# A graph layer on one core: 8 rows per partition, adj in 4 MB row tiles, preparation shared with GpSimd

## The chip, the cores and the metric

The kernel runs on one core of a Trainium2 chip. The metric is the device time in microseconds, the median of several runs. All data are float32.

## The reference

x is 8192 x 64 and adj is 8192 x 8192. What is computed, cut to what matters:

```python
h = jnp.maximum(_layernorm(x, axis=-1), 0.0)
Ax = adj @ h
outer = 0.01 * jnp.sum(h * Ax, axis=1, keepdims=True)
return x + (1.0 - 0.1 * h - outer)
```

The kernel uses that the sum over features of h * (adj @ h) is, for a row i, the sum over columns j of adj[i, j] times the product of the rows i and j of h. It computes that Gram matrix h hT on TensorE, block by block, and VectorE multiplies each block with the same block of adj and sums along the columns. So adj, 268 MB, is read once and never multiplied as a matrix.

## The kernel before

**Rows and tiles.** The 8192 rows are cut into 64 row tiles of 128 rows. A row tile (b, r) takes the rows b*512 + p*4 + r for the 128 partitions p, since each partition holds R = 4 neighbouring rows of x. The view of adj is

```python
x_v = x.rearrange("(b p r) d -> p b (r d)", p=P, r=R)
adj_v = adj.rearrange("(b p r) c -> b r p c", p=P, r=R)
```

so in one row tile the rows of neighbouring partitions lie 4 rows (128 KB) apart in memory. adj_rows holds four row tiles (R buffers of 128 x 8192), each loaded in two halves of 4096 columns (HALVES, 2 MB, 16 KB per partition) with a semaphore of its own per half.

**The main loop.** Per row tile there are NG = 4 groups of 2048 columns. TensorE makes one group of the Gram matrix with 8 matmuls (gram_group, L255 to L263: two passes over four banks of 512 columns, since h is split into a high and a low part) into one of the two halves of the PSUM tensor gram. VectorE multiplies it with adj in place and sums (sum_columns, L221, one instruction at L224). The semaphore gram_ready counts groups made, gram_used groups summed. TensorE waits in half_free (L265) until the group two before has been summed. VectorE waits for the half of adj at every second group (sum_row_tile, L229). SP waits in slot_free (L118) until both groups of a half buffer are summed, and then loads the same half for four row tiles later (load, L114).

**The end of the loop.** The last row tile is loaded in pieces, LAST: three of 2048 columns, then 1024, 512 and 512, and VectorE sums it in these pieces (L241 to L244). ScalarE reduces a tile's partial sums to one number per row and adds it to base (finish, L344), then stores four row tiles at a time (store, L353). The last piece is added by VectorE (L250), and the last store follows.

**The weights.** The 128 columns of hT that belong to a row tile are copied by ScalarE into weights (lay_weights, L323), double buffered, a row tile ahead of their use.

**The preparation.** x comes in four quarters (NQ) of 2048 rows. For each quarter VectorE sums the features (L174), subtracts the mean (centre, L175), sums the squares that ScalarE made (half_variance, L180), takes ScalarE's square root to a reciprocal with one Newton step (normalise, L194 to L197), applies it with the maximum (L199), and splits h in two parts per quarter into a masked high part (L208) and the rest (L209), into one of two hilo buffers. TensorE transposes the parts (L288), ScalarE copies them into hT (take_hT, L315). A part's buffer is written again when the part two before has been transposed. Nearly all of that is done before VectorE's first sum. The first group of the Gram matrix is made when three quarters are transposed (L276 to L281). GpSimd makes the identity matrix, and after all splits it computes 1 - 0.1 h and adds it to x, per quarter (L152, L156).

## Time and profile before

| | us |
|---|---|
| median of 3 runs | 649.96 (649.78 to 650.14) |
| the profiled execution: its span | 649.4 |
| VectorE busy in it | 608.5 |
| TensorE matmuls busy in it | 552.2 |
| ScalarE busy in it | 138.1 |
| GpSimd busy in it | 14.5 |

The span runs from the first to the last instruction of the one execution that was profiled; it is the time of that execution that the profile gives, and the runs' median stands 0.56 us above it. An engine is busy while one of its instructions runs; two engines can be busy at once. The DMA row of the page and the DMA share of a window give the mean busy share of the core's 16 DMA engines. In a list of waits the name behind the arrow is what ended the idle time. A packet is one contiguous piece that a DMA engine moves.

### The profile page before, as it was taken

What the parts mean: (1) busy time and instruction counts of PE and PEld (TensorE: products, weight loads), DVE (VectorE), ACT (ScalarE), POOL (GpSimd) and SP (SyncE); (2) the same over time, 40 slices, a digit from 0 to 9 for tenths busy, and PEclk for the clock granted to TensorE, in tenths of its full rate; (3) what the DMA queues carried; (4) which work ended last, traced back from release to release, by engine and by line L of the source; (5) the groups of instructions that cost most, each with busy time, mean ns of one, the idle gap of its engine ahead of it and who ended that gap; (6) DMA issues with size and microseconds to landing.
All of it is one profiled execution on the core that took longest, in us unless ns stands there. A gap on an engine that the chain in (4) does not pass through costs nothing.

```text
span 649.4 us, 7119 instructions
## 1 busy us (share of the span) xinstructions
PE 552.2 (85%) x2112; PEld 375.9 (58%) x2112; DVE 608.5 (94%) x569; ACT 138.1 (21%) x410; POOL 14.5 (2%) x14
## 2 busy tenths in 40 slices
PE   0589999999999999999999998888888888888886
PEld 0466666666666666666666666555555565655554
DVE  7989999999999999999999999899899989989988
ACT  3431221122112211221122112212212112112110
POOL 0071000000000000000000000000000000000000
PEclk9899999999999999999999999999999999999999
DMA  8999999999999999999999999999999999999994
GB/s 329 430 430 424 430 428 427 429 431 428 427 430 428 431 428 427 429 429 429 426 432 428 429 430 426 429 431 427 428 431 428 428 429 428 430 430 427 426 425 186
DMA packets 23572, 272.69 MB, mean 420 GB/s; under 512 B 2576, under 2 KB 6672, under 8 KB 7056
## 3 DMA queue, kind: packets, MB, share of 16 engines
q1 hardware_dynamic: 21120, 270.54, 98.0%
q10 hardware_dynamic: 2448, 2.10, 0.9%
q8 instruction: 2, 0.03, 0.0%
q14 instruction: 2, 0.02, 0.0%
HBM read 270.53 MB, written 2.10 MB: 420 GB/s over the span
## 4 chain that ended last, share of the span: by engine, by line
DMA 37%; PE 30%; DVE 18%; issue 13%; DVEq 1%; ACT 0%; SPq 0%
DMA adj_rows<-adj 36%; PE gram L261 29%; DVE adj_rows L224 14%; DVE h L175 1%; DVE total L174 1%; DVE half_var L180 1%; DVEq L224 1%; DVE h L199 1%; PE gram L288 1%; DMA base<-x 1%; DVE hilo L209 1%; ACT hT L321 0%; DVE hilo L208 0%; DVEq L233 0%; DVEq L236 0%
## 5 line engine op out<-in xcount | busy, mean ns | idle before, releaser
L224 DVE SCALAR_TENSOR_TENSOR adj_rows<-adj_rows,gram 128x2048 f32<-128x2048 f32 (+1 forms) x258 | 576.3, 2269 | 33.2 <-DMA adj_rows<-adj 20.0
L261 PE MATMUL gram<-hT,weights 128*128 128x512 f32 x2048 | 540.6, 406 | 68.0 <-DVE adj_rows L224 58.6
L261 PEld LDWEIGHTS gram<-hT,weights 128*128 128x128 f32 x2048 | 365.0, 188 | 243.2 <-DVE adj_rows L224 123.0
L326 ACT CAST weights<-hT 128x128 fp32r (+1 forms) x64 | 26.9, 421 | 379.4 <-PE gram L261 379.4
L347 ACT ACTIVATE unread<-partial 128x4 f32 (+1 forms) x64 | 13.1, 205 | 98.3 <-DVE adj_rows L224 94.8
L288 PE MATMUL gram<-ident,hilo 128*128 128x128 f32 x64 | 12.1, 367 | 24.3 <-DVE hilo L209 24.3
L327 ACT CAST weights<-hT 64x128 fp32r (+1 forms) x64 | 26.9, 420 | 0.7
L328 ACT CAST weights<-hT 64x128 fp32r (+1 forms) x64 | 26.9, 420 | 0.7
L288 PEld LDWEIGHTS gram<-ident,hilo 128*128 128x128 f32 x64 | 11.0, 194 | 25.0 <-issue 17.6
L351 ACT ACTIVATE base<-base,outer (+1 forms) x64 | 22.3, 349 | 7.9 <-ACT unread L347 0.3
L224 DVE DVE_READ_ACCUMULATOR adj_rows<-adj_rows,gram (+1 forms) x258 | 21.3, 83 | 0.0
L347 ACT ACTIVATION_READ_ACCUMULATOR unread<-partial 128x1 f32 x64 | 12.0, 187 | 0.0
L321 ACT CAST hT<-gram 128x512 fp32r<-128x512 f32 x16 | 8.7, 591 | 7.1 <-PE gram L288 7.1
L156 POOL TENSOR_TENSOR base<-base,h 128x1024 f32<-128x1024 f32 x4 | 9.6, 2392 | 0.3
L174 DVE TENSOR_REDUCE total<-base 128x16 f32<-128x1024 f32 x4 | 4.9, 1214 | 4.3 <-DMA base<-x 4.3
L313 ACT ACTIVATE gram<-h 128x1024 f32<-128x1024 f32 x4 | 4.1, 1027 | 13.8 <-DVE h L175 13.8
L209 DVE TENSOR_TENSOR hilo<-h,hilo 128x512 f32<-128x512 f32 x8 | 5.5, 692 | 0.3
L199 DVE SCALAR_TENSOR_TENSOR h<-h,newton 128x1024 f32<-128x1024 f32 x4 | 4.9, 1225 | 0.1
L175 DVE SCALAR_TENSOR_TENSOR h<-total,base 128x1024 f32<-128x1024 f32 x4 | 4.9, 1224 | 0.1
L152 POOL TENSOR_SCALAR h<-h 128x1024 f32<-128x1024 f32 x4 | 4.2, 1056 | 35.4 <-DVE hilo L209 35.2
L180 DVE TENSOR_REDUCE half_var<-gram 128x16 f32<-128x1024 f32 x4 | 4.9, 1218 | 0.0
L208 DVE TENSOR_SCALAR hilo<-h 128x512 int32<-128x512 int32 x8 | 3.4, 423 | 0.1
(15 smaller groups left out, 8.3 us busy)
## 6 DMA issues: line engine op xcount, KB each, us to landing
adj_rows<-adj SPq DMA_DIRECT2D x126, 2048.0 KB, 29.1
adj_rows<-adj SPq DMA_DIRECT2D x3, 1024.0 KB, 32.4
base<-x SPq DMA_DIRECT2D x4, 512.0 KB, 6.0
out<-base ACTq DMA_DIRECT2D x15, 128.0 KB, 9.2
adj_rows<-adj SPq DMA_DIRECT2D x1, 512.0 KB, 33.2
adj_rows<-adj SPq DMA_DIRECT2D x2, 256.0 KB, 33.0
out<-base ACTq DMA_DIRECT2D x1, 96.0 KB, 4.9
out<-base ACTq DMA_DIRECT2D x1, 32.0 KB, 1.5
```

The source lines that it names most:

```text
L174: chain(nc.vector.reduce_sum(total[:, q, :], x_q, AX.X))
L175: nc.vector.scalar_tensor_tensor(out=h[:, q, :, :], in0=over_features(total[:, q, :]), scalar=1.0 / D, in1=x_q, op0=ALU.mult, op1=ALU.subt ...
L180: summing = nc.vector.reduce_sum(half_var[:, q, :], sq(q), AX.X)
L209: nc.vector.tensor_tensor(lo, h_k, hi, ALU.subtract).then_inc(split, 1)
L224: return nc.vector.scalar_tensor_tensor(out=a, in0=a, scalar=1.0, in1=gram[:, c // GC % 2, c % GC:c % GC + w], op0=ALU.mult, op1=ALU.mult, ...
L261: ins = nc.tensor.matmul(gram[:, g % 2, k * BANK:(k + 1) * BANK], weights[:, r % 2, s, :], hT[:, c:c + BANK], start=(s == 0), stop=(s == 1))
L288: ins = nc.tensor.transpose(bank(n)[:, r * P:(r + 1) * P], rows, ident[:, :])
L326: nc.scalar.copy(weights[:, r % 2, 0, :], rows[:, b, r, :])
L327: nc.scalar.copy(weights[0:D, r % 2, 1, :], rows[D:2 * D, b, r, :])
L328: nc.scalar.copy(weights[D:2 * D, r % 2, 1, :], rows[0:D, b, r, :]).then_inc(weights_ready, 1)
L347: nc.scalar.activation(unread[:, 0:pieces], partial[:, b, r, 0:pieces], ACT.Copy, scale=-R_CONST, accum_out=outer[:, r:r + 1]).then_inc(ou ...
L351: nc.scalar.activation(y, y, ACT.Identity, bias=outer[:, r:r + 1]).then_inc(out_ready, 1)
```

## The change

R becomes 8, so a row tile takes rows b*1024 + p*8 + r, and the rows of neighbouring partitions lie 256 KB apart. adj_rows keeps four buffers (SLOTS). A row tile is loaded by one DMA of 4 MB, 32 KB per partition, and has one semaphore; a buffer is loaded again when all four groups of its tile are summed. The last tile is loaded in five pieces of 4096, 2048, 1024, 512 and 512 columns, and summed in the same pieces as before. out is stored eight row tiles at a time, the last eight in three parts.

In the preparation GpSimd subtracts the mean for two of the four quarters and makes the low part for six of the eight parts. VectorE makes the means for GpSimd, and keeps the other two quarters and the last two parts. The feature sums and the negated reciprocal roots lie in PSUM. ScalarE loads the table of the square root at the start with a dummy. The first group of the Gram matrix is made when two quarters are transposed, and TensorE makes two groups of the next tile before it waits for VectorE in that tile. GpSimd's base additions stay behind its share of the splits.

```diff
...
-    R = 4
+    R = 8
     NB = N // (P * R)
-    HALVES = 2
-    HC = N // HALVES
+    NT = NB * R
+    SLOTS = 4
+    NI = NT // SLOTS
+    RB = R // SLOTS
     GC = 2048
     BANK = 512
     GB = GC // BANK
     NG = N // GC
...
+    RG = SLOTS * NG
     NQ = 4
...
+    NU = NT // 4
...
+    PT = QT // PARTS
+    PU = UQ // PARTS
+    POOL_Q = 2
+    POOL_PARTS = PARTS * (NQ - 1)
+
+    LAST_LOADS = [(0, 2 * GC), (2 * GC, GC), (3 * GC, GC // 2), (3 * GC + GC // 2, GC // 4), (N - GC // 4, GC // 4)]
+    LAST = [(0, GC, 0), (GC, GC, 0)] + [(c, w, i) for i, (c, w) in enumerate(LAST_LOADS) if i > 0]
...
-        def bank(n):
-            return gram[:, 1, n % GB * BANK:(n % GB + 1) * BANK]
 
         def sq(q):
             return gram[:, 0, q % 2 * QT * D:(q % 2 + 1) * QT * D].rearrange("p (t d) -> p t d", d=D)
 
+        def total(q):
+            return gram[:, 1, q * QT:(q + 1) * QT]
+
+        def neg_rstd(q):
+            return gram[:, 1, (NQ + q) * QT:(NQ + q + 1) * QT]
...
+        def half_of(n):
+
+            return 0 if n == 0 else (n + 1) % 2
+
...
-                sp.dma_start(adj_rows[:, r, half * HC:(half + 1) * HC],
-                             adj_v[b, r, :, half * HC:(half + 1) * HC]).then_inc(adj_loaded[r][half], 16)
-
-            def slot_free(b, r, half):
-
-                sp.wait_ge(gram_used, (b - 1) * GPB + (r * NG + (half + 1) * (HC // GC) + 1))
+            def load(b, r):
+                sp.dma_start(adj_rows[:, r % SLOTS, :], adj_v[b, r, :, :]).then_inc(adj_loaded[r % SLOTS], 16)
+
+            def slot_free(b, r):
+
+                rounds = b * RB + (r // SLOTS - 1)
+                k = r % SLOTS
+                sp.wait_ge(gram_used, rounds * RG + (k + 1) * NG)
...
             for r in range(R):
-                for half in range(HALVES):
-                    load(0, r, half)
+                if r >= SLOTS:
+                    slot_free(0, r)
+                load(0, r)
             with sp.Fori(1, NB - 1) as b:
                 for r in range(R):
-                    for half in range(HALVES):
-                        slot_free(b, r, half)
-                        load(b, r, half)
+                    slot_free(b, r)
+                    load(b, r)
...
-                    slot_free(NB - 1, r, half)
-                    load(NB - 1, r, half)
-            for i, (c, w) in enumerate(LAST):
-                if c % HC == 0:
-                    slot_free(NB - 1, R - 1, c // HC)
-                sp.dma_start(adj_rows[:, R - 1, c:c + w],
+                slot_free(NB - 1, r)
+                load(NB - 1, r)
+            slot_free(NB - 1, R - 1)
+            for i, (c, w) in enumerate(LAST_LOADS):
+                sp.dma_start(adj_rows[:, SLOTS - 1, c:c + w],
                              adj_v[NB - 1, R - 1, :, c:c + w]).then_inc(last_loaded[i], 16)
...
+            for q in range(NQ - POOL_Q, NQ):
+                x_q = base[:, q * QB:(q + 1) * QB, :].rearrange("p b (r d) -> p (b r) d", r=R)
+                pool.wait_ge(x_loaded[q], 16)
+                pool.wait_ge(mean_ready, q - (NQ - POOL_Q) + 1)
+                mean_q = mean[:, q - (NQ - POOL_Q), :].unsqueeze(2).to_broadcast([P, QT, D])
+                nc.gpsimd.tensor_tensor(h[:, q, :, :], mean_q, x_q, ALU.subtract).then_inc(pool_centred, 1)
+            for part in range(POOL_PARTS):
+                q, k = part // PARTS, part % PARTS
+                pool.wait_ge(high_ready, part + 1)
+                h_k = h[:, q, k * PT:(k + 1) * PT, :]
+                hi = hilo[:, part % 2, :, 0, :]
+                lo = hilo[:, part % 2, :, 1, :]
+                nc.gpsimd.tensor_tensor(lo, h_k, hi, ALU.subtract).then_inc(pool_split, 1)
+            pool.wait_ge(pool_split, POOL_PARTS)
             for q in range(NQ):
+                if q == NQ - 1:
+                    pool.wait_ge(dve_split, PARTS)
                 nc.gpsimd.tensor_scalar(h[:, q, :, :], h[:, q, :, :], -B_CONST, F_CONST,
                                         ALU.mult, ALU.add).then_inc(decay_ready, 1)
                 pool.wait_ge(decay_ready, q + 1)
...
-                chain(nc.vector.reduce_sum(total[:, q, :], x_q, AX.X))
-                nc.vector.scalar_tensor_tensor(out=h[:, q, :, :], in0=over_features(total[:, q, :]), scalar=1.0 / D,
+                chain(nc.vector.reduce_sum(total(q), x_q, AX.X))
+                nc.vector.scalar_tensor_tensor(out=h[:, q, :, :], in0=over_features(total(q)), scalar=1.0 / D,
                                                in1=x_q, op0=ALU.mult, op1=ALU.subtract).then_inc(centred, 1)
...
+            def mean_for_pool(q):
+                x_q = base[:, q * QB:(q + 1) * QB, :].rearrange("p b (r d) -> p (b r) d", r=R)
+                m = mean[:, q - (NQ - POOL_Q), :]
+                dve.wait_ge(x_loaded[q], 16)
+                chain(nc.vector.reduce_sum(total(q), x_q, AX.X))
+                nc.vector.tensor_single_scalar(m, total(q), 1.0 / D, ALU.mult).then_inc(mean_ready, 1)
...
-                summing = nc.vector.reduce_sum(half_var[:, q, :], sq(q), AX.X)
-                if q < NQ - 1:
-                    chain(summing)
-                else:
-                    summing.then_inc(gram_used, 1)
-                    dve.wait_ge(gram_used, 1)
+                nc.vector.reduce_sum(half_var[:, q, :], sq(q), AX.X).then_inc(squares_summed, 1)
+                dve.wait_ge(squares_summed, q + 1)
...
-                chain(nc.vector.scalar_tensor_tensor(out=h[:, q, :, :], in0=h[:, q, :, :], scalar=0.0,
-                                                     in1=over_features(t), op0=ALU.min, op1=ALU.mult))
-                for k in range(PARTS):
-                    part = q * PARTS + k
-                    if part >= 2:
-                        dve.wait_ge(transposed, PB * (part - 1))
-                    h_k = h[:, q, k * PT:(k + 1) * PT, :]
-                    hi = hilo[:, part % 2, :, 0, :]
-                    lo = hilo[:, part % 2, :, 1, :]
-                    chain(nc.vector.tensor_single_scalar(hi.bitcast(i32), h_k.bitcast(i32), HI_MASK, ALU.bitwise_and))
-                    nc.vector.tensor_tensor(lo, h_k, hi, ALU.subtract).then_inc(split, 1)
...
+                chain(nc.vector.scalar_tensor_tensor(out=neg_rstd(q), in0=t, scalar=1.5, in1=y,
+                                                     op0=ALU.subtract, op1=ALU.mult))
+                nc.vector.scalar_tensor_tensor(out=h[:, q, :, :], in0=h[:, q, :, :], scalar=0.0,
+                                               in1=over_features(neg_rstd(q)), op0=ALU.min,
+                                               op1=ALU.mult).then_inc(normalised, 1)
+
+            def high(part):
+                q, k = part // PARTS, part % PARTS
+                if k == 0:
+                    dve.wait_ge(normalised, q + 1)
+                if part >= 2:
+                    dve.wait_ge(transposed, PU * (part - 1))
+                hi = hilo[:, part % 2, :, 0, :]
+                h_k = h[:, q, k * PT:(k + 1) * PT, :]
+                return nc.vector.tensor_single_scalar(hi.bitcast(i32), h_k.bitcast(i32), HI_MASK, ALU.bitwise_and)
+
+            def split(part):
+                q, k = part // PARTS, part % PARTS
+                chain(high(part))
+                h_k = h[:, q, k * PT:(k + 1) * PT, :]
+                hi = hilo[:, part % 2, :, 0, :]
+                lo = hilo[:, part % 2, :, 1, :]
+                nc.vector.tensor_tensor(lo, h_k, hi, ALU.subtract).then_inc(dve_split, 1)
+
+            nc.vector.memset(warm[:, :], 1.0).then_inc(warm_ready, 1)
             centre(0)
+            mean_for_pool(2)
             centre(1)
+            mean_for_pool(3)
             half_variance(0)
-            for q in range(NQ):
+            half_variance(1)
+            for q in range(NQ - 1):
+                normalise(q)
+                for part in range(q * PARTS, (q + 1) * PARTS):
+                    high(part).then_inc(high_ready, 1)
                 if q + 2 < NQ:
-                    centre(q + 2)
-                if q + 1 < NQ:
-                    half_variance(q + 1)
-                normalise(q)
...
+                    half_variance(q + 2)
+            normalise(NQ - 1)
+            for part in range(POOL_PARTS, PARTS * NQ):
+                split(part)
...
+            dve.wait_ge(adj_loaded[0], 16)
+            sum_group(0, 0, 0, half_of(0))
+            with dve.Fori(0, NI - 1) as i:
+                for k in range(SLOTS):
+                    for g in range(1, NG):
+                        sum_group(i, k, g, half_of(NG + g))
+                    if k + 1 < SLOTS:
+                        dve.wait_ge(adj_loaded[k + 1], i * 16 + 16)
+                        sum_group(i, k + 1, 0, half_of(NG))
+                    else:
+                        dve.wait_ge(adj_loaded[0], i * 16 + 32)
+                        sum_group(i + 1, 0, 0, half_of(NG))
+            for k in range(SLOTS - 1):
+                if k > 0:
+                    dve.wait_ge(adj_loaded[k], NI * 16)
...
-            for i, (c, w) in enumerate(LAST):
-                dve.wait_ge(last_loaded[i], 16)
-                dve.wait_ge(gram_ready, (NB - 1) * GPB + (R - 1) * NG + c // GC + 1)
...
+            for i, (c, w, load) in enumerate(LAST):
+                dve.wait_ge(last_loaded[load], 16)
+                dve.wait_ge(gram_ready, NT * NG - NG + c // GC + 1)
+                sum_columns(SLOTS - 1, half_of(NG + c // GC), c, w, last_partial[:, i:i + 1]).then_inc(gram_used, 1)
+
...
+            def transpose(n):
+                part = n // PU
+                if n % PU == 0:
+                    if part < POOL_PARTS:
+                        pe.wait_ge(pool_split, part + 1)
+                    else:
+                        pe.wait_ge(dve_split, part - POOL_PARTS + 1)
+                if n >= 3:
+                    pe.wait_ge(hT_ready, n - 2)
...
-            pe.wait_ge(hT_ready, NB)
-
...
+            pe.wait_ge(ident_ready, 1)
+            for n in range(2 * UQ):
+                transpose(n)
+            pe.wait_ge(squares_summed, NQ)
+            pe.wait_ge(weights_ready, 1)
+            gram_group(0, 0, half_of(0))
+            for n in range(2 * UQ, NU):
+                transpose(n)
+            pe.wait_ge(gram_used, 1)
+            gram_group(0, 1, half_of(1))
+            pe.wait_ge(hT_ready, NU)
+
+            def rest_and_next(i, k, last):
+                for g in range(2, NG):
+                    half_free(i, k * NG + g)
+                    gram_group(k % 2, g, half_of(NG + g))
+                if not last:
+                    pe.wait_ge(weights_ready, i * SLOTS + (k + 2))
+                    for g in range(2):
+                        half_free(i, (k + 1) * NG + g)
+                        gram_group((k + 1) % 2, g, half_of(NG + g))
+
+            with pe.Fori(0, NI - 1) as i:
+                for k in range(SLOTS):
+                    rest_and_next(i, k, False)
+            for k in range(SLOTS):
+                rest_and_next(NI - 1, k, k == SLOTS - 1)
...
-            for q in range(NQ):
-                act.wait_ge(variance, q + 1)
-                nc.scalar.activation(std[:, q, :], half_var[:, q, :], ACT.Sqrt, scale=2.0).then_inc(std_ready, 1)
-                if q + 2 < NQ:
-                    square(q + 2)
-                if q >= 1:
-                    take_hT(q - 1)
-                if q == 1:
-                    act.wait_ge(hT_ready, 1)
-                    lay_weights(0, 0)
-            take_hT(NQ - 1)
...
+            root(0)
+            square(2)
+            root(1)
+            square(3)
+            take_hT(0)
+            take_hT(1)
+            root(2)
+            take_hT(2)
+            take_hT(3)
+            act.wait_ge(hT_ready, UQ)
+            lay_weights(0, 0)
+            root(3)
+            for n in range(UQ, NU):
+                take_hT(n)
+            act.wait_ge(hT_ready, NU)
+            lay_weights(0, 1)
+
...
-            act.wait_ge(hT_ready, NB)
-            lay_weights(0, 1)
-            for r in range(2, R):
-                act.wait_ge(gram_ready, (r - 1) * NG)
-                lay_weights(0, r)
-                if r == 2:
-                    act.wait_ge(base_ready, NQ)
-                finish(0, r - 2)
...
+            def row_tile(b, r, first=False, last=False):
+
+                if not (first and r == 0) and not (last and r == R - 1):
+                    act.wait_ge(gram_ready, (b * R + r) * NG)
+                    lay_weights(b + (r + 1) // R, (r + 1) % R)
+                if r > 0:
+                    finish(b, r - 1)
+                elif not first:
+                    finish(b - 1, R - 1)
+                    act.wait_ge(out_ready, b * R)
+                    store(b - 1, 0, R)
+
+            for r in range(R):
+                if r == 1:
+                    act.wait_ge(base_ready, 1)
+                row_tile(0, r, first=True)
+            act.wait_ge(base_ready, NQ)
...
```

## Rows read from the trace of the kernel before

**Rows 1.** The page: span, VectorE, DMA share in 40 slices, the load queue.
```profile
span 649.4 us, 7119 instructions
...
PE 552.2 (85%) x2112; PEld 375.9 (58%) x2112; DVE 608.5 (94%) x569; ACT 138.1 (21%) x410; POOL 14.5 (2%) x14
...
DMA  8999999999999999999999999999999999999994
...
q1 hardware_dynamic: 21120, 270.54, 98.0%
```
**Rows 2.** Windows: us, busy PE PEld DVE ACT POOL (instructions), clock, DMA share, GB/s.
```profile
0.00:2.00 2.00, 0.00 (x0) 0.00 (x0) 0.00 (x0) 1.26 (x1) 0.70 (x6) 1.00 0.02 6
...
300.00:400.00 100.00, 90.85 (x346) 61.20 (x345) 97.25 (x87) 20.12 (x64) 0.00 (x0) 1.00 1.01 429
...
610.00:615.00 5.00, 4.55 (x19) 2.91 (x17) 4.55 (x5) 0.00 (x0) 0.00 (x0) 1.00 1.00 421
...
615.00:620.00 5.00, 4.29 (x17) 2.85 (x16) 4.37 (x5) 1.90 (x6) 0.00 (x0) 1.00 1.02 435
```
**Rows 3.** Waits: who waited for whom, us in total, times, longest us.
```profile
DVE adj_rows L224 <- DMA adj_rows<-adj: 20.0, 47, 0.7
...
DVE adj_rows L224 <- PE gram L261: 7.9, 31, 2.6
```
**Rows 4.** Timeline of the end: start us, us, engine, line, operation [idle before].
```profile
618.59 2.29 DVE L224 SCALAR_TENSOR_TENSOR adj_rows<-adj_rows,gram 128x2048 f32<-128x2048 f32 x1 [0.63 <-DMA adj_rows<-adj]
...
633.28 2.29 DVE L224 SCALAR_TENSOR_TENSOR adj_rows<-adj_rows,gram 128x2048 f32<-128x2048 f32 x1 [0.39 <-DMA adj_rows<-adj]
...
642.42 2.29 DVE L224 SCALAR_TENSOR_TENSOR adj_rows<-adj_rows,gram 128x2048 f32<-128x2048 f32 x1
...
644.64 1.22 DVE L224 SCALAR_TENSOR_TENSOR adj_rows<-adj_rows,gram 128x1024 f32<-128x1024 f32 x1
...
647.29 0.23 DVE L250 SCALAR_TENSOR_TENSOR base<-partial,base 128x64 f32<-128x64 f32 x1 [0.21 <-ACT base L351]
...
647.55 0.36 ACTq L354 DMA_DIRECT2D out<-base  x1
```
**Rows 5.** DMA view of 2.7 to 7 us: packets and the queue.
```profile
DMA packets 1345, 1.34 MB, mean 311 GB/s; under 512 B 38, under 2 KB 1345, under 8 KB 1345
...
q1 hardware_dynamic: 1345, 1.34, 94.4%
```
**Rows 6.** DMA view of 108 to 116 us: packets and the queue.
```profile
DMA packets 229, 3.42 MB, mean 428 GB/s; under 512 B 20, under 2 KB 20, under 8 KB 20
...
q1 hardware_dynamic: 229, 3.42, 100.5%
```
**Rows 7.** Timeline of the start: the first four sums and the ninth load.
```profile
36.86 2.29 DVE L224 SCALAR_TENSOR_TENSOR adj_rows<-adj_rows,gram 128x2048 f32<-128x2048 f32 x1 [0.31 <-PE gram L261]
...
43.92 0.08 DVE L224 DVE_READ_ACCUMULATOR adj_rows<-adj_rows,gram  x1
...
44.18 0.34 SPq L115 DMA_DIRECT2D adj_rows<-adj  x1
...
46.32 2.29 DVE L224 SCALAR_TENSOR_TENSOR adj_rows<-adj_rows,gram 128x2048 f32<-128x2048 f32 x1
```
**Rows 8.** Page: groups of the preparation, xcount | busy us, mean ns of one.
```profile
L156 POOL TENSOR_TENSOR base<-base,h 128x1024 f32<-128x1024 f32 x4 | 9.6, 2392 | 0.3
...
L175 DVE SCALAR_TENSOR_TENSOR h<-total,base 128x1024 f32<-128x1024 f32 x4 | 4.9, 1224 | 0.1
...
L209 DVE TENSOR_TENSOR hilo<-h,hilo 128x512 f32<-128x512 f32 x8 | 5.5, 692 | 0.3
...
L152 POOL TENSOR_SCALAR h<-h 128x1024 f32<-128x1024 f32 x4 | 4.2, 1056 | 35.4 <-DVE hilo L209 35.2
...
L208 DVE TENSOR_SCALAR hilo<-h 128x512 int32<-128x512 int32 x8 | 3.4, 423 | 0.1
```
**Rows 9.** DMA view of 647 to 650 us: rate in 40 slots of 75 ns.
```profile
GB/s 0 0 0 0 0 0 0 0 0 0 0 0 0 0 0 0 0 0 3 164 188 79 4 0 0 0 0 0 0 0 0 0 0 0 0 0 0 0 0 0
```

More of the change, by code:

```diff
@@ L36, in gnn_layer @@
     NG = N // GC
-    GPB = NG * R
-    LAST = [(g * GC, GC) for g in range(NG - 1)] + [(N - GC, GC // 2), (N - GC // 2, GC // 4), (N - GC // 4, GC // 4)]
+    RG = SLOTS * NG
     NQ = 4
@@ new lines, in transpose @@
+            def transpose(n):
[7 more added lines that the diff above has]
+                    pe.wait_ge(hT_ready, n - 2)
+                for r in range(4):
+                    rows = hilo[:, part % 2, n % PU * 4 + r, :, :].rearrange("p s d -> p (s d)")
@@ L309, in square, with root, take_hT @@
             def square(q):
[L310 removed]
+                if q < NQ - POOL_Q:
+                    act.wait_ge(centred, q + 1)
+                else:
+                    act.wait_ge(pool_centred, q - (NQ - POOL_Q) + 1)
                 if q >= 2:
[L312 removed]
+                    act.wait_ge(squares_summed, q - 1)
                 nc.scalar.activation(sq(q), h[:, q, :, :], ACT.Square).then_inc(squared, 1)
[L315 to L321 removed]
+            def root(q):
+                act.wait_ge(variance, q + 1)
+                nc.scalar.activation(std[:, q, :], half_var[:, q, :], ACT.Sqrt, scale=2.0).then_inc(std_ready, 1)
+            def take_hT(n):
+                act.wait_ge(transposed, n + 1)
+                b, first = n * 4 // R, n * 4 % R
+                src = bank(n).rearrange("k (r p) -> k p r", r=4)
+                dst = hT[:, b * P * R:(b + 1) * P * R].rearrange("k (p r) -> k p r", r=R)[:, :, first:first + 4]
+                nc.scalar.copy(dst, src).then_inc(hT_ready, 1)
             def lay_weights(b, r):
@@ L377, in _ @@
-            store(NB - 1, end=R - 1)
-            finish(NB - 1, 3, pieces=len(LAST) - 1)
+            def row_tile(b, r, first=False, last=False):
[8 more added lines that the diff above has]
+                    store(b - 1, 0, R)
@@ new lines, in _ @@
+            for r in range(R):
[3 more added lines that the diff above has]
+            act.wait_ge(base_ready, NQ)
+            with act.Fori(1, NB - 1) as b:
+                for r in range(R):
+                    row_tile(b, r)
+            for r in range(R):
+                row_tile(NB - 1, r, last=True)
+                if r == R - SLOTS:
+                    act.wait_ge(out_ready, NT - SLOTS)
+                    store(NB - 1, 0, R - SLOTS)
@@ new lines, in _ @@
+            act.wait_ge(out_ready, NT - 1)
+            store(NB - 1, R - SLOTS, R - 1)
+            act.wait_ge(gram_used, NI * RG + len(LAST) - NG - 1)
+            nc.scalar.activation(unread[:, 0:len(LAST) - 1], last_partial[:, 0:len(LAST) - 1], ACT.Copy,
+                                 scale=-R_CONST, accum_out=outer[:, R - 1:R]).then_inc(outer_ready, 1)
+            act.wait_ge(outer_ready, NT)
+            y = base[:, NB - 1, (R - 1) * D:R * D]
+            nc.scalar.activation(y, y, ACT.Identity, bias=outer[:, R - 1:R]).then_inc(out_ready, 1)
@@ L379, in _ @@
             act.wait_ge(last_ready, 1)
-            store(NB - 1, first=R - 1)
-            act.wait_ge(stored, 16 * (NB + 1))
+            store(NB - 1, R - 1, R)
+            act.wait_ge(stored, 16 * (NB + 2))
 def kernel(x, adj, L0_gnn_t):
```

135 lines of the change are left out of this document (42 added, 93 removed).

## The prediction

> **What bounds the kernel now.** I read the page first: a span of 649.4 us with the DMA row at 9 in almost every slice and VectorE busy 94% [rows 1]. Two resources look full, so I asked for windows. In the middle of the kernel the 16 DMA engines are busy for the whole time, at 429 GB/s, while VectorE has gaps: 97.25 of 100 us [rows 2]. The waits say which one yields: VectorE stands for its data 47 times, 20.0 us in all, and for TensorE only 7.9 us [rows 3]. The timeline of the end shows the pattern: from 618.59 to 633.28 VectorE starts each half row tile (2 MB) the moment it lands, three halves in 14.69 us, 4.90 us a half [rows 4]. So the DMA stream sets the pace from about 2 us, when x starts to arrive (6 GB/s on average up to there), until adj has landed. Only two ends lie outside: what VectorE has still to do after the last landing that it waits for (633.28), 16.1 us to the end of the span, and the start, where the stream must not run dry before VectorE frees the first buffer.
>
> The sum is made against the profiled execution, span 649.4 us. The median of the runs is 649.96; I carry the 0.56 us between them along.
>
> **The stream.** What changes is the number of packets. In a window with x alone, 1345 packets took 94.4% of 16 engines over 4.3 us: 48.3 ns for 1 KB [rows 5]. In a window with adj alone, 229 packets, 20 of them tiny, took 100.5% of 8 us; over the 209 large ones that is 615 ns for 16 KB [rows 6]. The line through both has 37.8 ns per KB and 10.5 ns per packet that doesn't depend on size; leaving the tiny packets out of the first window as well (1307 instead of 1345) gives 12 ns, and charging the 20 tiny ones as packets 9 to 10. I take 10 ns. Packets seem to run back to back, since eight of them at 612 ns fill the 4.90 us of a half tile [rows 4].
>
> With 8 rows per partition a row tile is 4 MB from one issue, 32 KB in one piece per partition where there were two of 16 KB. Per engine and tile that is 8 packets fewer: up to the landing of the 63rd tile 63 x 8 x 10 ns = 5.0 us, and one closing semaphore packet less per tile, some 0.4 us. x comes in 2 KB pieces instead of 1 KB, 64 packets fewer per engine, 0.6 us; the stores of out likewise 60 fewer, 0.5 us. Sum: 6.5 us earlier. The trace has no 32 KB packet, so the bounds are 0 (a long row is cut in two again, or the cost grows with bytes alone) and 8 (12 ns a packet); I take 10 ns because sizes sixteen-fold apart lie on that line.
>
> **The end.** VectorE now waits for the whole 4 MB of a tile, not for its half. The last such wait was for half a tile, after which six groups' worth of sums remained: five full groups from 633.28 to 644.64, 2.27 us each, then the short pieces of the last tile [rows 4]. After the change the same bytes, the second-last tile's last, release four groups instead of two, so two more groups come behind that landing: 2 x 2.27 = 4.55 us later. The last tile is still cut, down to the same 1024, 512 and 512 columns, and the closing work (one small VectorE sum, the store issued at 647.55) is the same. Bounds 4.4 and 4.7, VectorE having been idle before the wait and TensorE holding two groups ready in both.
>
> **The start.** The four buffers hold 16 MB as before, but a buffer comes free only when all four groups of its tile are summed. The stream runs dry after x (64 packets of some 86 ns on each engine from 2.0 us, so 7.5) and four tiles of 9.71 us: at 46.3. From release to first packet took 1.1 us: in this trace the first half was released when the second sum's output ended at 43.92, SP issued at 44.18 [rows 7], and the last store went from an issue at 647.55 to its first bytes in the nineteenth slot of 75 ns from 647.0, 0.8 us [rows 4, 9]. So tile 0 must be done by 45.2. Now it is done at 48.6, 11.75 us after VectorE's first sum at 36.86 [rows 7]. The preparation gives VectorE back two centrings (1.22 each) and six subtractions (0.69 each), 6.6 us, and adds three tiny instructions (0.23 each by the smallest like it, at 647.29), net 5.9 [rows 4, 8]. New in the chain is a wait on GpSimd: part 6 can't be split until part 4 is transposed, and that waits on GpSimd's subtraction, half of its 2.39 us for 1024 columns, 1.2 [rows 8]. I take two of these back, 2.4: first sum at 33.4, tile 0 done at 45.1, no stall. Bounds: tile 0 done at 42.7 gains nothing, since the stream can't be ahead of itself; if all of the gain is lost again, 48.6 and a stall of 3.4 us. From there on four sums of 2.29 take VectorE 9.2, less than the stream's 9.71 a tile, so a stall here isn't followed by another, but it isn't made up either.
>
> Whether the two engines disturb each other I can't read: GpSimd's 2.39 us additions ran beside VectorE's sums, which took 2.29 as always [rows 7, 8], yet those sums read one operand from PSUM. The Trainium skill, "SBUF — State Buffer", section "Who interferes with whom", says that a VectorE instruction with both inputs in SBUF, or in a fast one-input mode, and a GpSimd instruction that reads SBUF exclude each other for a whole instruction. No row here has such a pair at one time. By the row the start costs nothing; by the rule it is the third rival below.
>
> **Other moves, at nothing.** SP has one wait and one issue per tile, and only later loads behind it. GpSimd's four base additions still end long before the store of the first rows; ScalarE needs the first at about 45. The warm-up square root moves a table load into the idle start of ScalarE. Weights are laid a tile ahead as before. If that cover went, TensorE's two groups in advance would be late next.
>
> **Sum.** 649.4 - 6.5 + 4.55 = 647.45, with the 0.56 us 648.0, 0.3% faster. About 0.2%, 1.3 us, is what a measurement of this kernel can tell from no change: 648.7 to 651.3 is no change.
>
> **The rivals.** First, the long row buys nothing: the transfer is cut back into 16 KB, or packets cost by bytes alone, so that for the loads the change doesn't do what it says. Then only x and out save (1.1 us) and the end costs 4.55: 653.4, slower. It decides as soon as less than 4.55 us is saved, 7 ns a packet. For it: no row has a packet above 16 KB. Against: the line through 1 and 16 KB.
>
> Second, the rows of a tile lie 256 KB apart in memory instead of 128 KB. If the 16 engines' reads then meet in memory more often, every packet grows, and 0.3% of 617 us (63 tiles of 9.80) undoes the gain. Two neighbouring windows of this trace stand at 421 and 435 GB/s around the 429 [rows 2]; if the stream ran at the lower one throughout, 1.9% or 12 us more: 660. Against: at 128 KB the engines run at their steady rate with no sign of it. The Trainium skill, "DMA: Bandwidth & Descriptors", section "Latency and other measured facts", has copies lose a few per cent at a pitch of 512 KB and far more above; no run here shows such a pitch yet.
>
> Third, the stream runs dry at the start because preparation is slower than I take it. If VectorE's fast masking instruction (512 columns in 0.42 against 0.69 us for a subtraction) or its subtractions have to wait for GpSimd, each loses up to one GpSimd instruction: the four that split parts 6 and 7 beside the base work 2 x (1.06 + 2.39) = 6.9 us, and some four small steps behind a 1.2 us subtraction 4.8 us [rows 8]. All of it puts tile 0 at 56.8 and the time at 659.6; only a quarter of it already makes 651. That pairs of such instructions exclude each other is the page's rule under the start. It decides from a tile 0 later than 47.2, where the stall has eaten the 1.95 us.
>
> **How the numbers follow.** Forecast 0.56, with its own range 646.6 to 649.8 (savings 5 to 8, stall up to 1.5), three quarters of it faster by over 0.2%. Long rows buy nothing 0.12. Pitch 0.06. Dry start 0.26, a third of it within no change, the rest slower. Faster 0.56 x 0.75 = 0.42; same 0.14 + 0.08 = 0.22; slower 0.12 + 0.06 + 0.18 = 0.36. The range runs from 646.6 to 655: it takes in the short packets and the smaller half of the dry starts, and leaves out the fuller ones, the pitch and a larger saving, about 2 in 10.
>
> **What would show it.** Right: packets of adj of 32 KB, half as many; 9.71 us from landing to landing in the last tiles; the 63rd tile landing near 626.8; seven full groups after it; the DMA row full through 46 us, with tile 0 done by 45. Wrong: two packets per row; landings 9.80 or more apart; a dip in the DMA row between 46 and 58 us with VectorE idle or its small instructions stretched beside GpSimd's.

## The result

The changed kernel takes 659.48 us (median of four runs, 659.03 to 660.92) beside 649.87 us for the kernel before on the same chip: 1.0154 times as long, interval 1.014 to 1.0169. It is slower, and outside the range.

The page of the changed kernel: its span, the DMA row of 40 slices (16.4 us each), the load queue, and three groups of the preparation (count, then busy us, mean ns of one, idle before).

```profile
span 657.6 us, 6695 instructions
...
DMA  9986999999999999999999999999999999999992
GB/s 367 425 358 256 409 439 435 430 433 431 433 431 433 429 433 435 433 430 435 431 433 431 431 435 429 434 429 435 429 435 432 433 433 431 433 431 431 431 418 99
...
q1 hardware_dynamic: 10880, 270.54, 95.9%
...
L185 POOL TENSOR_TENSOR base<-base,h 128x1024 f32<-128x1024 f32 x4 | 10.0, 2511 | 0.3
L176 POOL TENSOR_TENSOR hilo<-h,hilo 128x512 f32<-128x512 f32 x6 | 8.1, 1369 | 9.2 <-DVE hilo L242 9.2
L242 DVE TENSOR_SCALAR hilo<-h 128x512 int32<-128x512 int32 x8 | 7.4, 932 | 0.2
```

Against [rows 1] the load queue has half the packets for the same bytes: rows of 32 KB do go as one packet. But the DMA row, which in the kernel before stands at 9 from the second slice to the last but one, has an 8 and a 6 in the slices from 32.9 to 65.8 us. And the masking instruction of the split, 423 ns in [rows 8], now takes 932 ns on average. The end, from VectorE's timeline (start us, duration us, engine, line, operation, idle before and what ended it):

```profile
617.29 2.29 DVE L271 SCALAR_TENSOR_TENSOR adj_rows<-adj_rows,gram 128x2048 f32<-128x2048 f32 x1 [0.61 <-DMA adj_rows<-adj]
...
627.02 2.29 DVE L271 SCALAR_TENSOR_TENSOR adj_rows<-adj_rows,gram 128x2048 f32<-128x2048 f32 x1 [0.72 <-DMA adj_rows<-adj]
...
636.82 2.29 DVE L271 SCALAR_TENSOR_TENSOR adj_rows<-adj_rows,gram 128x2048 f32<-128x2048 f32 x1 [0.77 <-DMA adj_rows<-adj]
...
652.74 1.22 DVE L271 SCALAR_TENSOR_TENSOR adj_rows<-adj_rows,gram 128x1024 f32<-128x1024 f32 x1
```

Whole tiles land 9.73 and 9.80 us apart, and from the last landing to the first short piece are seven full groups, 15.92 us. In [rows 4] the last landing waited for was at 633.28 and the span ended 16.1 us later; here it is at 636.82 and the span ends 20.8 us later. So of the 8.2 us between the two spans 4.7 are the longer tail, as forecast, and 3.5 a later stream, where one 6.5 us earlier had been forecast: 10.0 us are missing, and they went at the start. Windows of the start (us; busy PE, PEld, DVE, ACT, POOL with instructions; granted clock; DMA share; GB/s):

```profile
40.00:46.00 6.00, 3.80 (x13) 2.98 (x13) 4.21 (x4) 3.01 (x6) 5.66 (x5) 0.50 1.00 431
46.00:48.00 2.00, 2.00 (x8) 1.55 (x8) 0.14 (x1) 0.04 (x1) 1.85 (x1) 0.73 0.19 74
48.00:50.00 2.00, 1.50 (x7) 0.92 (x5) 2.00 (x1) 0.00 (x0) 0.00 (x0) 1.00 0.00 0
...
52.00:54.00 2.00, 1.91 (x9) 1.32 (x8) 1.89 (x3) 1.34 (x3) 0.00 (x0) 1.00 0.00 0
54.00:56.00 2.00, 1.71 (x8) 1.10 (x7) 2.00 (x3) 0.65 (x3) 0.00 (x0) 1.00 0.63 180
```

The stream stops between 46 and 48 us and moves nothing for some eight microseconds. The timeline says why; rows of VectorE (DVE), GpSimd (POOL) and TensorE (PE) from 14 us on:

```profile
13.62 1.90 POOL L169 TENSOR_TENSOR h<-mean,base 128x1024 f32<-128x1024 f32 x1 [1.82 <-DVE mean L212]
14.64 0.91 DVE L218 TENSOR_SCALAR half_var<-half_var 128x16 f32<-128x16 f32 x1
...
16.71 0.17 DVE L218 TENSOR_SCALAR half_var<-half_var 128x16 f32<-128x16 f32 x1
...
19.47 2.60 POOL L176 TENSOR_TENSOR hilo<-h,hilo 128x512 f32<-128x512 f32 x2 [3.95 <-DVE hilo L242]
...
20.89 1.21 DVE L218 TENSOR_SCALAR half_var<-half_var 128x16 f32<-128x16 f32 x1
...
30.07 2.73 POOL L176 TENSOR_TENSOR hilo<-h,hilo 128x512 f32<-128x512 f32 x2 [2.61 <-DVE hilo L242]
...
31.63 1.20 DVE L227 TENSOR_TENSOR newton<-newton,half_var 128x16 f32<-128x16 f32 x1
...
33.08 1.22 DVE L230 SCALAR_TENSOR_TENSOR h<-h,gram 128x1024 f32<-128x1024 f32 x1
...
34.05 2.34 POOL L185 TENSOR_TENSOR base<-base,h 128x1024 f32<-128x1024 f32 x1
34.34 2.34 DVE L242 TENSOR_SCALAR hilo<-h 128x512 int32<-128x512 int32 x1
36.47 1.10 POOL L181 TENSOR_SCALAR h<-h 128x1024 f32<-128x1024 f32 x1
36.71 1.41 DVE L250 TENSOR_TENSOR hilo<-h,hilo 128x512 f32<-128x512 f32 x1
37.66 2.66 POOL L185 TENSOR_TENSOR base<-base,h 128x1024 f32<-128x1024 f32 x1
38.03 2.57 DVE L242 TENSOR_SCALAR hilo<-h 128x512 int32<-128x512 int32 x1
...
38.17 1.97 PE L334 MATMUL gram<-ident,hilo 128*128 128x128 f32 x8 [4.22 <-DVE hilo L250]
...
41.97 2.27 DVE L271 SCALAR_TENSOR_TENSOR adj_rows<-adj_rows,gram 128x2048 f32<-128x2048 f32 x1
...
47.86 2.29 DVE L271 SCALAR_TENSOR_TENSOR adj_rows<-adj_rows,gram 128x2048 f32<-128x2048 f32 x1 [3.61 <-PE gram L315]
...
52.47 2.29 DVE L271 SCALAR_TENSOR_TENSOR adj_rows<-adj_rows,gram 128x2048 f32<-128x2048 f32 x1
```

Read the pairs. GpSimd's base addition runs from 34.05 to 36.39; VectorE's mask, 0.42 us long when alone, "runs" from 34.34 to 36.68 and ends 0.3 us after it. The next pair does the same: 40.32 and 40.60. The subtraction beside the decay multiplication takes 1.41 instead of 0.69, and a scaling of 16 columns 0.91 or 1.21 instead of 0.17: the second of these ends at 22.10, and GpSimd's two subtractions beside it at 22.07. None of these VectorE rows shows an idle time: the stall sits inside the duration, so no list of waits has it. The first sum comes at 41.97, the fourth ends at 54.76, and only then is the first buffer free.

### The profile page after: what moved, and what is told of

It is laid out like the page before. It is cut to its first block, busy times and chain, and to the rows that moved or that the text cites. A ratio compares the mean times of both kernels' runs of the same rounds, so it can differ in the third digit from the quotient of the medians.

```text
span 657.6 us, 6695 instructions
## 1 busy us (share of the span) xinstructions
PE 555.7 (85%) x2112; PEld 377.1 (57%) x2112; DVE 613.3 (93%) x564; ACT 141.9 (22%) x410; POOL 27.0 (4%) x22
## 4 chain that ended last, share of the span: by engine, by line
PE 35%; DVE 29%; issue 24%; DMA 10%; DVEq 1%; POOL 0%; SPq 0%; ACT 0%
PE gram L315 35%; DVE adj_rows L271 25%; DMA adj_rows<-adj 9%; DVEq L271 1%; DVE hilo L242 1%; DMA base<-x 1%; DVE h L230 1%; PE gram L334 1%; DVE half_var L216 1%; DVE gram L211 0%; DVE half_var L218 0%; DVE newton L227 0%; DVE hilo L250 0%; POOL hilo L176 0%; DVE newton L226 0%
## 5 line engine op out<-in xcount | busy, mean ns | idle before, releaser
L391 ACT CAST weights<-hT 64x128 fp32r (+1 forms) x64 | 28.8, 450 | 0.7
L390 ACT CAST weights<-hT 64x128 fp32r (+1 forms) x64 | 28.8, 450 | 0.7
L176 POOL TENSOR_TENSOR hilo<-h,hilo 128x512 f32<-128x512 f32 x6 | 8.1, 1369 | 9.2 <-DVE hilo L242 9.2
L242 DVE TENSOR_SCALAR hilo<-h 128x512 int32<-128x512 int32 x8 | 7.4, 932 | 0.2
L203 DVE TENSOR_REDUCE gram<-base 128x16 f32<-128x1024 f32 x2 | 2.4, 1222 | 3.2 <-DMA base<-x 3.2
L230 DVE SCALAR_TENSOR_TENSOR h<-h,gram 128x1024 f32<-128x1024 f32 x4 | 4.9, 1220 | 0.1
L169 POOL TENSOR_TENSOR h<-mean,base 128x1024 f32<-128x1024 f32 x2 | 3.8, 1900 | 10.2 <-DVE mean L212 10.2
(23 smaller groups left out, 20.8 us busy)
```

The costliest lines, as they stand in the source:

```text
L230: nc.vector.scalar_tensor_tensor(out=h[:, q, :, :], in0=h[:, q, :, :], scalar=0.0, in1=over_features(neg_rstd(q)), op0=ALU.min, op1=ALU.mu ...
L242: return nc.vector.tensor_single_scalar(hi.bitcast(i32), h_k.bitcast(i32), HI_MASK, ALU.bitwise_and)
L390: nc.scalar.copy(weights[0:D, r % 2, 1, :], rows[D:2 * D, b, r, :])
L391: nc.scalar.copy(weights[D:2 * D, r % 2, 1, :], rows[0:D, b, r, :]).then_inc(weights_ready, 1)
```

## The experiments

The theory: at the start VectorE's two-operand and fast one-input instructions stand still while GpSimd runs, above all beside GpSimd's base work, which the change lets begin two splits too early. The rivals: the long rows gain nothing or the wider pitch costs; the sharing of the preparation itself costs, whatever the place of the base work; the tail costs more than counted.

The bracket behind a time is its ratio to the kernel before on the same chip, with the interval. The runs were made on three chips, where the kernel before took 649.96 us (e1 to e4), 650.29 (e5 to e8) and 649.82 (e9, e10); so a difference between runs of two chips is open by up to 0.5 us.

### e1_base_last: GpSimd's base work after VectorE's last split

```diff
             for q in range(NQ):
-                if q == NQ - 1:
+                if q == 0:
                     pool.wait_ge(dve_split, PARTS)
```

> Edit: GpSimd starts its base additions only after VectorE's last split; all else as in the changed kernel. Theory (a VectorE instruction that masks, or that reads two operands from SBUF, waits for a whole GpSimd instruction that reads SBUF): the masks of parts 6 and 7 go from 2.34 and 2.57 back to 0.42 us, the two subtractions from 1.41 to 0.69, so the first sum moves from 41.97 to about 36.5, tile 0 is done near 49, the stream restarts some 5.5 us earlier: 654. Rival (the chain through GpSimd's subtractions is what makes preparation late, the stretched instructions are only slack taken up): first sum stays at 41 to 42, 659.

652.25 us, 1.0037 [1.0023, 1.0051]: 7.2 us of the loss are gone with one condition. VectorE's timeline of this kernel:

```profile
33.74 0.43 DVE L242 TENSOR_SCALAR hilo<-h 128x512 int32<-128x512 int32 x1
34.21 0.69 DVE L250 TENSOR_TENSOR hilo<-h,hilo 128x512 f32<-128x512 f32 x1
...
35.88 2.28 DVE L271 SCALAR_TENSOR_TENSOR adj_rows<-adj_rows,gram 128x2048 f32<-128x2048 f32 x1
40.51 2.29 DVE L271 SCALAR_TENSOR_TENSOR adj_rows<-adj_rows,gram 128x2048 f32<-128x2048 f32 x1 [2.34 <-PE gram L315]
...
45.12 2.29 DVE L271 SCALAR_TENSOR_TENSOR adj_rows<-adj_rows,gram 128x2048 f32<-128x2048 f32 x1
```

Mask and subtraction have their old lengths, and the first sum comes 6.1 us earlier. The second sum follows 4.63 us after the first instead of 5.89, which gives the other 1.3 us: TensorE's granted clock is 1.00 from 40 to 46 us here, and was 0.50 (the lower of its two levels, 1.2 GHz of 2.4) in the changed kernel, where TensorE had stood 4.2 and 2.0 us for VectorE's stretched splits just before. The 16 matmuls before the second sum take 3.92 us here and took 5.19 there. GpSimd's base work now runs from 36.13 to 50.5 us beside VectorE's sums, which keep their 2.29 us. The stream still runs dry, though shorter (same columns as above):

```profile
46.00:48.00 2.00, 1.70 (x8) 1.10 (x7) 2.00 (x3) 0.95 (x4) 1.92 (x2) 1.00 0.13 45
48.00:50.00 2.00, 1.92 (x8) 1.24 (x8) 1.88 (x3) 0.13 (x1) 1.92 (x2) 1.00 0.92 262
```

### e2_splits_on_dve and e3_no_sharing: how much the sharing itself is worth

Both keep GpSimd's base work last, as e1 does. e2 also gives all eight low parts back to VectorE; e3 gives it the whole preparation in the old order, GpSimd keeping the base work alone.

```diff
-    POOL_Q = 2
-    POOL_PARTS = PARTS * (NQ - 1)
+    POOL_Q = 0
+    POOL_PARTS = 0
...
             for q in range(NQ):
-                if q == NQ - 1:
-                    pool.wait_ge(dve_split, PARTS)
+                if q == 0:
+                    pool.wait_ge(dve_split, PARTS * NQ)
```

(The diff is e3's; e2 leaves POOL_Q at 2.)

> Edit: VectorE makes all eight low parts itself; GpSimd keeps two centrings, and its base additions come after the last split. Theory: six subtractions come back to VectorE (some 3.7 us), but no mask, Newton step or half-variance scaling beside a GpSimd subtraction is stretched any more (4 us in the changed kernel), nor beside base work (5.5 us): first sum near 35 to 36, tile 0 done near 47 to 48, 651 to 653, no later than the run with the base work alone put last. Rival (sharing the splits is what saves VectorE time): first sum later than in that run, by up to 3.7 us.

> Edit: preparation all on VectorE, in the order of the kernel before; GpSimd only adds to base after the last split; 4 MB tiles and the rest as changed. Theory: no VectorE instruction stretched, first sum at 36.9 as before, tile 0 done near 48.6, the stream dry for about 3 us where the changed kernel has it dry for 9: 652 to 653. If the stream ran dry for another reason than preparation, it stays dry for 9 us: 659.

652.72 us (1.0045 [1.0028, 1.0062]) and 652.42 us (1.004 [1.0026, 1.0054]): the same as e1 within the intervals. The first sum starts at 36.44 and 36.16, against 35.88 in e1. So sharing the preparation gains 0.3 to 0.6 us at the first sum and nothing at the end. In e1's timeline the 5.9 us that it takes off VectorE go into five small steps stretched beside GpSimd (three scalings and two Newton steps, together 4.7 us longer than alone) and a wait of 1.1 us for the third quarter of x, which the new order wants early; VectorE waits nowhere for GpSimd. It also shows that what is left over the kernel before, 2.5 us, isn't the sharing.

### e4_16k_packets: the changed kernel with each tile in two transfers

Every 4 MB tile is issued as two DMAs of 16 KB a partition; VectorE and SP still go by whole tiles.

```diff
-                sp.dma_start(adj_rows[:, r % SLOTS, :], adj_v[b, r, :, :]).then_inc(adj_loaded[r % SLOTS], 16)
+                for c in (0, N // 2):
+                    sp.dma_start(adj_rows[:, r % SLOTS, c:c + N // 2],
+                                 adj_v[b, r, :, c:c + N // 2]).then_inc(adj_loaded[r % SLOTS], 16)
```

> Edit: each 4 MB tile is loaded by two DMAs of 4096 columns on one semaphore; VectorE still waits for the whole tile; all else as changed. Theory (10 ns a packet don't depend on its size): landings of the last tiles 9.80 us apart instead of 9.72, packets 612 ns, the kernel 5 us later than the changed one: 664.5. If long packets buy nothing: 659.5. If the 256 KB between rows of neighbouring partitions costs anything: packets over 615 ns and landings over 9.85 us apart, later still.

663.9 us, 1.0207 [1.019, 1.0225], 4.4 us above the changed kernel: the long packets do gain. The DMA view from 108 to 116 us of the changed kernel, and then of e4:

```profile
DMA packets 118, 3.44 MB, mean 430 GB/s; under 512 B 13, under 2 KB 13, under 8 KB 13
...
q1 hardware_dynamic: 118, 3.44, 99.6%
```

```profile
DMA packets 227, 3.42 MB, mean 428 GB/s; under 512 B 18, under 2 KB 18, under 8 KB 18
...
q1 hardware_dynamic: 227, 3.42, 100.5%
```

Worked as in the prediction, 105 packets in 0.996 x 16 x 8 us are 1214 ns for 32 KB, and 209 in 1.005 x 16 x 8 us are 615 ns for 16 KB, which is what [rows 6] gave. Two short packets cost 16 ns more than a long one (by the median single packet, 612 ns before and 1214 ns after the change, it is 10). And e4 has the changed kernel's pitch of 256 KB between partitions with the old packet size and the old packet time: the pitch costs nothing. The Trainium skill, "DMA: Bandwidth & Descriptors", section "Latency and other measured facts", puts its loss at 512 KB and above; that size wasn't run here.

### e8_sums_in_sbuf: which instructions the exclusion takes in

In the changed kernel one operand of the centring and of the normalisation lies in PSUM. Here the feature sums and the negated reciprocal roots lie in SBUF, and nothing else changes.

```diff
         def total(q):
-            return gram[:, 1, q * QT:(q + 1) * QT]
+            return total_sb[:, q, :]
...
         def neg_rstd(q):
-            return gram[:, 1, (NQ + q) * QT:(NQ + q + 1) * QT]
+            return neg_sb[:, q, :]
```

> Edit: the changed kernel with the feature sums and the negated reciprocal roots in SBUF instead of PSUM. Theory (only a VectorE instruction with two SBUF operands or in the fast mode waits for GpSimd): the second centring of VectorE, 1.22 us beside GpSimd's centring in the changed kernel, now lasts until that one ends, about 2.1 us; the last normalisation the same beside base work; the first sum 1 to 2 us later than 41.97, 660 to 661.5. Rival (GpSimd slows whatever VectorE does in proportion, by memory traffic): the centring stays at 1.22 us, 659.5.

661.0 us, 1.0177 [1.016, 1.0193]; the first sum starts at 43.03, 1.1 us later than in the changed kernel. Its timeline:

```profile
9.11 1.21 DVE L205 TENSOR_REDUCE total_sb<-base 128x16 f32<-128x1024 f32 x1
9.36 1.90 POOL L171 TENSOR_TENSOR h<-mean,base 128x1024 f32<-128x1024 f32 x1 [7.88 <-DVE mean L214]
10.36 1.98 DVE L206 SCALAR_TENSOR_TENSOR h<-total_sb,base 128x1024 f32<-128x1024 f32 x1
...
33.29 1.97 DVE L232 SCALAR_TENSOR_TENSOR h<-h,neg_sb 128x1024 f32<-128x1024 f32 x1
```

The centring and the normalisation that were 1.22 us beside GpSimd with one operand in PSUM (L230 at 33.08 above) take 1.98 and 1.97 with both in SBUF; the one-input reduction beside the same GpSimd instruction keeps 1.21. The exclusion works the other way too: the GpSimd addition that falls into the second half of the normalisation lasts 3.19 us, where it took 2.34 in the changed kernel. So it isn't traffic in general: it is the kind of operands. That is also why the sums, with one operand in PSUM, were never disturbed in [rows 7].

### e5_first_halves: e3 with the first reload of each buffer in two halves

SP waits for the first two groups of a tile, loads the first half, then waits for the tile.

```diff
+            for k in range(SLOTS):
+                sp.wait_ge(gram_used, k * NG + NG // 2)
+                sp.dma_start(adj_rows[:, k, 0:N // 2], adj_v[0, SLOTS + k, :, 0:N // 2]).then_inc(first_half[k], 16)
+                slot_free(0, SLOTS + k)
+                sp.dma_start(adj_rows[:, k, N // 2:N], adj_v[0, SLOTS + k, :, N // 2:N]).then_inc(adj_loaded[k], 16)
```

> Edit: on the kernel without sharing (652.42 us), the first reload of each of the four buffers is two DMAs of 2 MB, the first issued when two of the tile's four groups are summed. Theory (the stream runs dry because a 4 MB buffer comes free late): no dry stretch at 46 to 50 us, the 63rd tile lands 3 us earlier, 649.3. If the dry stretch costs nothing in the end: 652.4.

650.9 us, 1.0007 [0.9998, 1.0016]: 1.5 us below e3, or 1.9 with each set beside the kernel before on its own chip; 3 were expected. The profile is of the longest of its ten runs; there the clock from 40 to 46 us was 0.68, the second sum waited 3.88 us for TensorE (2.68 in e3), and the DMA share of 46 to 50 us was 0.91 and 0.94 where e3 has 0.30 and 0.88.

### e6_tail_halves and e7_both_ends: only the second-last tile cut

e6 is e3 with the second-last tile in two halves, each waited for by itself; e7 is e5 with that tile in quarters and the last one cut as in the kernel before.

```diff
-            for r in range(R - 1):
+            for r in range(R - 2):
                 slot_free(NB - 1, r)
                 load(NB - 1, r)
+            slot_free(NB - 1, R - 2)
+            for j in range(PIECES):
+                w = N // PIECES
+                sp.dma_start(adj_rows[:, SLOTS - 2, j * w:(j + 1) * w],
+                             adj_v[NB - 1, R - 2, :, j * w:(j + 1) * w]).then_inc(piece_loaded[j], 16)
```

> Edit: on the kernel without sharing (652.42 us), the second-last tile is loaded in two halves and VectorE waits for each by itself. Theory (two more groups stand behind the last full-tile landing): 4.3 us earlier, 648.1, the closing stretch after that tile's last landing back from 20.8 to about 16.4 us. If the wait for the whole tile is hidden by TensorE or the last pieces: 652.4.

> Edit: both ends together: first reloads in halves, the second-last tile in four pieces, the last tile in the pieces of the kernel before; no sharing. Theory: 3 us at the start, 4.3 us at the end and some 2 us more there since VectorE no longer falls behind in the second-last tile: 643, faster than the kernel before by 1%. If the two ends share their gain, 646 to 648.

Both missed: 652.04 us (1.0029 [1.0017, 1.004]) and 649.81 us (0.9995 [0.9987, 1.0004]), 0.4 us below e3 (0.7 with each set beside the kernel before on its own chip) and 1.1 below e5, not 4 to 6. VectorE's timeline of e6:

```profile
620.06 2.29 DVE L266 SCALAR_TENSOR_TENSOR adj_rows<-adj_rows,gram 128x2048 f32<-128x2048 f32 x1 [0.74 <-DMA adj_rows<-adj]
...
626.80 2.28 DVE L266 SCALAR_TENSOR_TENSOR adj_rows<-adj_rows,gram 128x2048 f32<-128x2048 f32 x1
...
629.20 2.29 DVE L266 SCALAR_TENSOR_TENSOR adj_rows<-adj_rows,gram 128x2048 f32<-128x2048 f32 x1
```

The last wait for data is now that for the tile before, at 620.06. Then VectorE has 9.1 us of work, and the half that it wants next, at 629.20, has long landed. It is one whole tile behind the stream because it waited for a whole tile, and it works off only the 0.6 us by which its 9.1 a tile are less than the stream's 9.7. A smaller last transfer helps only an engine that has caught up with it.

### e9_last_block_halves and e10_first_and_last: halves for the last eight tiles

e9 is e3 with every tile of the last block loaded and waited for in halves, the last one in pieces as before the change; e10 adds e5's first halves.

```diff
                 slot_free(NB - 1, r)
-                load(NB - 1, r)
+                k = r % SLOTS
+                sp.dma_start(adj_rows[:, k, 0:N // 2], adj_v[NB - 1, r, :, 0:N // 2]).then_inc(half_loaded[k], 16)
+                sp.dma_start(adj_rows[:, k, N // 2:N], adj_v[NB - 1, r, :, N // 2:N]).then_inc(adj_loaded[k], 16)
```

> Edit: on the kernel without sharing (652.42 us), the last eight tiles are loaded in halves and VectorE waits for each half; the last tile in the pieces of the kernel before. Theory (VectorE runs behind the stream by one whole wait, 9.1 us a tile against 9.7, and works off only 0.6 us of that per tile, so halving the wait of one tile gained 0.7): over eight tiles it works off 4.5 us; 648.2 less a little for shorter packets, 648.5. Rival (the end is bound by something else, the stream's own last pieces or TensorE): no more than the one tile gained, 652.

> Edit: the same, and the first reload of each buffer in halves. Theory: the gains of both ends add, 650.9 less 4.2: 646.7, faster than the kernel before by 0.5%. If they share their gain: 648 to 649.

e9: 649.44 us, 0.9987 [0.9977, 0.9996], 3.0 us below e3 (2.8 beside the kernel before on each chip). Its VectorE works without a wait for data from 560.78 to 611.34, five tiles in which it catches up, and from there waits for halves again. e10: 646.17 us, 0.9941 [0.9927, 0.9955], faster than both kernels. The start of e10 in windows, and its end in VectorE's timeline:

```profile
46.00:48.00 2.00, 1.85 (x8) 1.20 (x7) 1.99 (x3) 1.06 (x5) 1.92 (x2) 1.00 0.96 401
48.00:50.00 2.00, 1.81 (x9) 1.16 (x8) 2.00 (x3) 0.17 (x1) 1.92 (x2) 1.00 1.01 426
```

```profile
618.16 2.29 DVE L266 SCALAR_TENSOR_TENSOR adj_rows<-adj_rows,gram 128x2048 f32<-128x2048 f32 x1 [0.23 <-DMA adj_rows<-adj]
...
627.95 2.29 DVE L266 SCALAR_TENSOR_TENSOR adj_rows<-adj_rows,gram 128x2048 f32<-128x2048 f32 x1 [0.39 <-DMA adj_rows<-adj]
```

The stream doesn't stop, and the last wait, for the half that ended at 633.28 in [rows 4], ends at 627.95, 5.3 us earlier. Its span of 644.2 closes 16.25 us later, as the kernel before did (16.1). The first halves gain 3.3 us on top of e9, and gained 1.5 to 1.9 on top of e3; why the same edit is worth less there was not settled (e5's one profile has the lower clock; its nine shorter runs left no profile).

## Why the prediction was wrong

**The stream** was right as a mechanism. 32 KB went as one packet; 9.73 and 9.80 us a tile stand by 9.71. Undisturbed, in e10, the last landing is 5.3 us earlier although eleven tiles keep their short packets, which at 8 x 10 ns each takes back 0.9: 6.2, forecast 6.5. That is against the profiled execution of the kernel before, which was itself some 1.3 us longer than the median one (below); the medians on e10's chip are only 3.65 us apart, 4.5 with the 0.9. So the saving lies between 4.5 and 6.2, and 6.5 was rather too much. The prediction drew its 10 ns from a line through two sizes, and two points always lie on a line; the test is e4, where two transfers a tile cost 4.4 us, of 5.0 forecast for the packets of adj alone. The first rival (long rows buy nothing) and the second (pitch) both fall with e4.

**The end** was right as a mechanism and in size for this kernel: 20.78 us from the last landing to the end of the span, forecast 16.1 + 4.55. What a cut could give back at that place was mis-sized in my later expectations (e6, e7): the two groups aren't the last tile's own, but a lag that VectorE carries through the whole kernel.

**The start** is the step that failed, at "I take two of these back, 2.4: first sum at 33.4, tile 0 done at 45.1, no stall". The first sum came at 41.97, 8.6 us later. e1 tells 6.1 of these: they are the base work, which I had placed "at nothing" by the rows of the kernel before. But there it starts only after VectorE's last split and meets nothing but sums; the change moves it into the last two splits, and the row of a harmless neighbour no longer applied. The other 2.5 us e1 keeps. The 2.4 were set aside for a wait for GpSimd that no row of either kernel shows on VectorE; what came in its place are the five 16-column steps behind GpSimd's subtractions, 4.7 us, and 1.1 us of waiting for x (1.8 in the changed kernel); of these, VectorE won back 0.6, since in e1 it begins 0.25 earlier than before the change and no longer waits 0.31 for TensorE at its first sum. With TensorE's lower clock after the first sum, 1.3 us against e1, tile 0 was done at 54.76, beyond even my bound of 48.6, which left out any disturbance: 9.6 us after the 45.2 that the stream could bear, and the 63rd tile landed 10.0 late.

This is the third rival, and its place, its mark (small instructions stretched beside GpSimd's, a dip from 46 to 58 us) and nearly its size (tile 0 at 56.8) are what came: 6.9 us for the base work stand by 6.1, and 4.8 for the small steps by 4.7. I gave it 0.26 because no row had such a pair at one time. The Trainium skill, "SBUF — State Buffer", section "Who interferes with whom", says that a VectorE instruction with two SBUF inputs, or in a mode that takes the second port as well, and a GpSimd instruction that reads SBUF block each other for a whole instruction, and that one with at most one SBUF input and no such mode does not. The trace agrees: the mask went from 0.42 to 2.34 us, the two-SBUF-operand form from 1.22 to 1.98 (e8), and the form with an operand in PSUM stayed at 1.22. An absent row was no evidence against it; the diff put the pairs side by side.

**The sum** also carried 0.56 us from the span to the median. In the later runs, of both kernels, a run's time stands 1.75 to 1.9 us above its own span (649.87 and 648.1; 659.35 and 657.6), so the profiled execution of before was some 1.3 us longer than the median one. The 11.5 us between 648.0 and 659.48 are thus 10.0 at the start, 0.1 at the end and 1.3 or so of this.

**Where the rest of the change stands.** Without the collision (e1) it is still 0.37% slower: the whole-tile buffers leave the stream dry for about 2 us at the start and VectorE one tile behind at the end, 4.7 us by the longer tail; together that is some 2 us more than the 4.4 that the long packets gain. Halves at these two places alone, with the preparation back on VectorE (e10), keep the gain.

## What to carry to other kernels

Before work is given to GpSimd, list what VectorE runs at that time: two SBUF operands or a fast one-input form can stand for nearly a whole GpSimd instruction (a mask of 0.42 us took 2.34 and 2.57 here), and it shows as longer durations, not as waits. Larger transfers saved some 10 ns a packet, but they also make buffers come free later and leave the consumer a whole transfer behind; cut the transfers where the stream starts and, early enough for the consumer to catch up, where it ends.

## What the runs showed that was not expected

- A scaling of 16 columns, 0.17 us alone, took 0.91 to 1.22 us beside GpSimd: the price is the time that GpSimd's instruction still has to run, not the size of one's own work.
- TensorE's granted clock was 0.50 from 40 to 46 us, after TensorE had waited 4.2 and 2.0 us for splits, and the second sum came 1.3 us later after the first than in e1, where the splits have their own length and the clock was 1.00. e4 and e8, which keep the collision, show 0.50 there too. What made it fall isn't shown: in e5, with no stretched split and no wait of TensorE above 2 us just before, it was 0.50 from 38 to 42 us as well.
- When the dry stream started again, the first 32 KB packets took 1.6 to 2.0 us where the steady ones take 1.21.
